# Edge lists and their ranks ahead of the self-edge histogram rounds, and the rounds split around one exchange unit

**Trace summary.** How to read it: one execution, slowest core, us unless ns; L and a number is a source line. 1 busy time by engine, 2 the same in 40 slices (tenths; PEclk the granted TensorE clock), 3 DMA queues, 4 the chain that set the end, 5 groups by cost and what they waited for, 6 DMA issues and landing times. The chain is left out here.

```text
span 5571.5 us, 58554 instructions
## 1 busy us (share of the span) xinstructions
PE 4265.3 (77%) x20740; PEld 2429.7 (44%) x20740; DVE 3213.8 (58%) x6178; ACT 1320.4 (24%) x1761; POOL 1115.3 (20%) x1132
## 2 busy tenths in 40 slices
PE   6999999994799984742995757579999565199477
PEld 2333333332578742421552436457785233055244
DVE  4666666666899963391011478688988337301136
ACT  2555455552310110110221202141101011022021
POOL 1111111110000025465014100000000635600500
PEclk9999999996876796875997877677769687599788
DMA  2000000003400010111221581341001011122138
GB/s 107 24 9 24 24 24 24 24 16 117 136 31 24 32 53 8 39 38 25 65 78 34 167 270 61 113 144 43 31 24 62 8 31 40 12 68 83 29 110 294
DMA packets 270884, 354.07 MB, mean 64 GB/s; under 512 B 35210, under 2 KB 233226, under 8 KB 269328
## 3 DMA queue, kind: packets, MB, share of 16 engines
q1 hardware_dynamic: 153936, 178.05, 9.6%
q10 hardware_dynamic: 83904, 148.92, 8.1%
q0 software_dynamic: 32768, 23.36, 2.3%
HBM read 234.87 MB, written 115.35 MB: 63 GB/s over the span
## 5 line engine op out<-in xcount | busy, mean ns | idle before, releaser
L1100 PE MATMUL l_pu<-l_tt,l_w 128*128 128x512 f32 x2048 | 1064.2, 647 | 263.4 <-ACT l_hid L1255 121.3
L1113 PE MATMUL l_pd<-l_w,l_hid 128*128 128x256 f32 x4096 | 1053.3, 401 | 17.5 <-issue 17.5
L1255 ACT ACTIVATE l_hid<-l_pu,l_b 128x512 f32<-128x512 f32 x512 | 351.1, 687 | 2376.3 <-PE l_pu L1100 1801.1
L1113 PEld LDWEIGHTS l_pd<-l_w,l_hid 128*128 128x128 f32 x4096 | 755.9, 195 | 163.3 <-issue 20.0
L370 DVE TENSOR_TENSOR at_pr<-at_ps,at_decay 128x1024 f32<-128x1024 f32 x512 | 603.5, 1216 | 194.1 <-PE at_ps L491 192.9
L1100 PEld LDWEIGHTS l_pu<-l_tt,l_w 128*128 128x128 f32 x2048 | 419.5, 208 | 596.9 <-issue 542.9
L298 ACT ACTIVATE at_ab<-at_pr 128x1024 f32<-128x1024 f32 x512 | 537.4, 1055 | 523.1 <-DVE at_pr L370 496.3
L1162 PE MATMUL l_ph<-l_one_hi,l_one_lo 128*128 128x64 bf16 x3584 | 442.9, 302 | 17.5 <-DVE l_one_hi L1465 17.5
L1162 PEld LDWEIGHTS l_ph<-l_one_hi,l_one_lo 128*128 128x128 bf16 x3584 | 440.6, 148 | 20.1 <-DVE l_one_hi L1465 19.1
L1047 POOL DMA_INDIRECT l_g<-hs_rows,l_i_src x336 | 317.6, 945 | 169.0 <-issue 105.0
L993 POOL DMA_INDIRECT slots<-l_list,l_to x288 | 280.6, 974 | 301.9 <-DVE l_to L1569 214.0
(11 more groups left out here) (326 smaller groups left out, 4725.7 us busy)
## 6 DMA issues: line engine op xcount, KB each, us to landing
l_tt<-tT ACTq DMA_DIRECT2D x132, 512.0 KB
ys<-l_yst ACTq DMA_DIRECT2D x112, 512.0 KB
l_yb<-ys SPq DMA_DIRECT2D x112, 512.0 KB, 8.8
at_xt<-in_x SPq DMA_DIRECT2D x16, 1024.0 KB, 5.3
l_xt<-x SPq DMA_DIRECT2D x32, 512.0 KB, 4.0
tT<-l_xnT ACTq DMA_DIRECT2D x32, 512.0 KB, 4.4
l_xo<-x SPq DMA_DIRECT2D x32, 512.0 KB, 5.0
x<-at_xt SPq DMA_DIRECT2D x8, 1024.0 KB, 4.3
```

What stands on the lines that cost most here:

```text
L1100: ins = pe.matmul(ps_u[q % 2][:, :], w1[:, (k // 16) % 2, c, P * q:P * q + P], tt[:, s, c, :], start=(c == 0), stop=(c == KK - 1))
L1113: ins = pe.matmul(out, hid[:, k % 2, c, P * r:P * r + P], w2[:, q % 2, c, :], start=False, stop=(c == MB - 1), skip_group_check=True)
L1255: act.activation(hid[:, k % 2, q, :], ps_u[q % 2][:, :], ACT.Gelu, bias=b1[:, k // 16, q:q + 1]).then_inc(s_act, 1)
```

**Timings so far.**

| | before |
|---|---|
| median of 3 runs (lowest to highest) | 5574.06 us (5547.04 to 5577.61) |
| the profiled execution: time, span | 5573.27 us, 5571.5 us |
| granted TensorE clock, mean | 0.832 |
| TensorE matmul busy | 4265.3 us (77%) |
| VectorE busy | 3213.8 us (58%) |
| ScalarE busy | 1320.4 us (24%) |
| GpSimd busy | 1115.3 us (20%) |

**Task.**

```python
h = (x_flat @ W_gat).reshape(M, HEADS, NUM_EXPERTS)          # M = 8192 tokens, 4 heads, 4 experts
src = jnp.concatenate([edge_index[0], loops]); dst = jnp.concatenate([edge_index[1], loops])
e = leaky_relu(a_src[src] + a_dst[dst], 0.2)
e_max = segment_max(e, dst); ee = exp(e - e_max[dst]); denom = segment_sum(ee, dst)
agg = segment_sum(h[src] * (ee / (denom[dst] + 1e-16))[:, :, None], dst) + b_gat
scores = _layernorm(agg, ln_gamma, ln_beta).reshape(M, HEADS, NUM_EXPERTS).mean(1)
topk_s, topk_i = jax.lax.top_k(scores, TOP_K); w = softmax(topk_s)
for ei in range(NUM_EXPERTS):
    g = jnp.where(topk_i == ei, w, 0.0).sum(-1)
    out = out + g[..., None] * (gelu(x @ W1[ei] + b1[ei]) @ W2[ei] + b2[ei])
```

**Change tried.** It alters the order of work in the layer block, in the programs of TensorE, ScalarE and VectorE alike. Before: seven rounds, lists, special edges' count, static ranks, leftover eights, unit. After: lists and leftover eights, static ranks, three rounds, unit, three rounds and the looped round, count. The expert steps ahead of the unit go from 14 to 8; the 6 that are left come in front of the first window. The tensors of the rank stage get memory of their own, since keys and codes must now outlive it. The number of rounds, ranks, scatters and steps stays.

```diff
+ROUNDS1 = 3
-PRE_UNIT = 14
+PRE_UNIT = 8
...
 # tensor engine
-            pe.wait_ge(s_hsb, NBLK)
-            pe.matmul(hist, zero[:, :], zero[:, 0:NT], start=True, stop=False, skip_group_check=True)
-            for r in range(ROUNDS0):
-                pre(PRE_ROUND)
-                histogram(lambda q: r * (RC // HIST) + q + 1)
-            pre(PRE_ROUND)
-            pe.wait_ge(s_round, 1)
-            n = pe.value_load(n_round[0:1, 0:1], min_val=1, max_val=SEG // 8)
-            with pe.Fori(0, n) as i:
-                histogram(lambda q: i * (RC // HIST) + (ROUNDS0 * (RC // HIST) + q + 1))
-            pe.matmul(hist, zero[:, :], zero[:, 0:NT], start=False, stop=True, skip_group_check=True).then_inc(s_loop, 1)
             pre(PRE_LISTS)
 
             for h in range(HALVES0):
...
+            pe.wait_ge(s_hsb, NBLK)
+            pe.matmul(hist, zero[:, :], zero[:, 0:NT], start=True, stop=False, skip_group_check=True)
+            for r in range(ROUNDS1):
+                pre(PRE_ROUND)
+                histogram(lambda q: r * (RC // HIST) + q + 1)
             pe.wait_ge(s_nums, 1)
             n_u = pe.value_load(n_unit[0:1, 0:1], min_val=1, max_val=MAXUNIT - UNITS0)
             pre(PRE_UNIT)
             unit_ranks(xu, n_u)
+            for r in range(ROUNDS1, ROUNDS0):
+                pre(PRE_ROUND)
+                histogram(lambda q: r * (RC // HIST) + q + 1)
+            pre(PRE_ROUND)
+            pe.wait_ge(s_round, 1)
+            n = pe.value_load(n_round[0:1, 0:1], min_val=1, max_val=SEG // 8)
+            with pe.Fori(0, n) as i:
+                histogram(lambda q: i * (RC // HIST) + (ROUNDS0 * (RC // HIST) + q + 1))
+            pe.matmul(hist, zero[:, :], zero[:, 0:NT], start=False, stop=True, skip_group_check=True).then_inc(s_loop, 1)
             pre(4 * PRE_PAIRS + 4 - at[0])
...
 # scalar engine
+            pre(PRE_LISTS)
+            pre(UNITS0)
+            pre(PRE_UNIT)
             for r in range(ROUNDS0 + 1):
                 pre(PRE_ROUND)
-            pre(PRE_LISTS)
-            pre(UNITS0)
-            pre(PRE_UNIT + 6)
+            pre(6)
             act.wait_ge(s_e0, 1)
             act.activation(ye[:, :, :, :], ym[:, :, :, :], ACT.Exp).then_inc(s_p0, 1)
...
 # vector engine: the rounds and the count go from here ...
-            for r in range(ROUNDS0):
-                def before(q):
-                    if r * EACH + q >= 2:
-                        dve.wait_ge(s_hist, r * EACH + q - 1)
-                round_of_eights(before)
...
+            with dve.Fori(0, n_b) as i:
+                steps[0] = 0
+                eights(m128, 0)
+                dve.sem_inc(s_m128, 1)
+                dve.wait_ge(s_rest, i * 16 + 16)
+                dve.sem_inc(s_go, 1)
+                dve.sem_clear(s_vec)
...
 # ... to behind the static list
+            rounds(0, ROUNDS1)
             restart()
             unit_places(xu, n_u)
             then(dve.tensor_reduce(most[:, :], base[:, :], AX.X, ALU.max))
             ceiling(windows[:, :], most[:, :], JT)
             then(dve.tensor_copy(n_win[:, :], windows[:, :]))
             dve.nop().then_inc(s_nwin, 1)
+            rounds(ROUNDS1, ROUNDS0)
+            then(dve.tensor_scalar(ia[:, 0:1], top2[:, 1:2], 7.0 - 8.0 * ROUNDS0, 8.0, ALU.add, ALU.max))
+            then(dve.tensor_scalar(n_round[:, 0:1], ia[:, 0:1], 3, None, ALU.logical_shift_right))
+            dve.nop().then_inc(s_round, 1)
+            n = dve.value_load(n_round[0:1, 0:1], min_val=1, max_val=SEG // 8)
+            restart()
+            with dve.Fori(0, n) as i:
+                steps[0] = 0
+                round_of_eights(lambda q: dve.wait_ge(s_hist, i * EACH + (ROUNDS0 * EACH + q - 1)))
+                dve.sem_clear(s_vec)
+            steps[0] = 0
+            dve.wait_ge(s_loop, 1)
+            then(dve.tensor_copy(count[:, :], hist))
```

More of the change, by code:

```diff
@@ L737, in ffn_layer @@
         yst = sb("yst", [P, 2, MTT, C])
+        with ExitStack() as loaded:
+            sb = tensors(loaded)
+            src = sb("src", [P, 2, ECH], I32)
+            dst = sb("dst", [P, 2, ECH], I32)
+        sb = tensors(ctx)
+        bits = sb("bits", [P, JT], I32)
+        pf = sb("pf", [P, LIST0])
+        pb = sb("pb", [P, LIST0], BF16)
+        line = sb("line", [P, LIST0])
+        one = sb("one", [P, 2, RANK, P], BF16)
+        hit = sb("hit", [P, RANK, P])
+        base = sb("base", [P, P])
+        slot = sb("slot", [P, LIST0])
+        off = sb("off", [P, IDX])
+        to = sb("to", [P, LIST0], I32)
+        to_u = sb("to_u", [P, IDX], I32)
+        rest = sb("rest", [P, 256])
         with ExitStack() as el:
@@ L741, in ffn_layer @@
             key = sb("key", [P, EC])
-            src = sb("src", [P, 2, ECH], I32)
-            dst = sb("dst", [P, 2, ECH], I32)
             fa = sb("fa", [P, ECH])
@@ L777, in ffn_layer @@
             sb = tensors(em)
[L778 to L788, removed]
             top = sb("top", [P, NT, GH])
@@ L1468, in _ @@
             EACH = RC // HIST
-            for k in range(2):
-                dve.wait_ge(s_tT[k], 16 * (NBLK // 2))
-            dve.wait_ge(s_iota, 16)
-            for r in range(ROUNDS0):
-                def before(q):
-                    if r * EACH + q >= 2:
-                        dve.wait_ge(s_hist, r * EACH + q - 1)
-                round_of_eights(before)
[L1477 to L1489, removed]
             codef = code[:, :].bitcast(F32)
@@ L1511, in _ @@
             dve.nop().then_inc(s_list0, 1)
+            dve.wait_ge(s_top, 1)
             dve.wait_ge(s_all, 1)
@@ L1593, in _, with rounds, before @@
                     slots_of(xa, q, to[:, IDX * q:IDX * q + IDX])
+            dve.nop().then_inc(xu["base"], 1)
             restart()
[L1595 to L1603, removed]
+            for k in range(2):
+                dve.wait_ge(s_tT[k], 16 * (NBLK // 2))
+            dve.wait_ge(s_iota, 16)
+            def rounds(begin, end):
+                for r in range(begin, end):
+                    def before(q):
+                        if r * EACH + q >= 2:
+                            dve.wait_ge(s_hist, r * EACH + q - 1)
+                    round_of_eights(before)
+            rounds(0, ROUNDS1)
             restart()
```

**Estimate beforehand.** The prediction took TensorE's order of work, not the sparse edge path, as the limit; -19 + 12 + 15 = +8 us a layer, +16 us for two layers, gave 5590 us, range 5525 to 5650.

**Outcome.** Change in run time: +0.53%.

| | before | after |
|---|---|---|
| median (lowest to highest) of 33 runs each | 5553.84 us (5528.56 to 5580.72) | 5581.45 us (5571.01 to 5603.55) |
| ratio after / before, 95% interval | | 1.0053 (1.0042 to 1.0064) |
| the profiled execution: time, span | 5573.27 us, 5571.5 us | 5574.36 us, 5572.5 us |

The change makes the kernel 0.53% slower, some 28 us, or 14 us for each of the two layer blocks. The two profiled executions hide this: that of before (5573.27 us) lies near the slow end of its runs, that of after (5574.36 us) near the fast end of its own. So the traces have to be read stage by stage.

The account below looks back on a forecast made before the run.

Parts of the forecast that it names:

- At most 15 us of idle time around the unit and some 4 us of start-up can be won: Unit's scatters and table load run beside later rounds: TensorE wins at most 15 us idle, some 4 us start-up: -19 us a layer.
- A second start costs 10 to 15 us, and 5 to 10 us more beside scatters: Rounds' second start, behind ranks: TensorE waits 10 to 15 us for VectorE's one-hot tiles, some 5 to 10 more beside scatters.
- The first start costs 5 to 10 us more, since it falls beside scatters: Rounds' first start, 8.1 us of TensorE's wait before: some 5 to 10 us more beside scatters, where engines ran under half pace.
- Nothing for the stage ahead of the ranks: Lists' stage ahead of the static ranks: the prediction's sum has no term for any TensorE wait there.
- The strongest counter-case: Rounds lose nothing beside scatters; hidden waits start the window's gathers some 30 us earlier a layer: about 5515 us.

**Why the prediction was right in its direction and short in its size.**

**What sets the end.** The forecast held that TensorE's order of work, not the sparse edge path, sets the end of a layer, since VectorE waits 248.7 us for an exponential that ScalarE issues behind 60 expert steps. This was right. With the gathers starting 21 us earlier the exponential came 3 us later; with VectorE held up by some 26 us ahead of the gathers, on the old order, the kernel took 1.0015 (0.9992 to 1.0038) of its time instead of the 1.009 that a limit in the sparse path would give, and the wait shrank to 217.8 us; and with 15 expert steps moved forward in the new order the gathers started 49 and 23 us later in the two layer blocks and the kernel was still some 65 us faster. The time, 5581.45 us, lies 9 us below the 5590 us that were forecast; but that forecast started from a median of 5574 us, so it meant +16 us, and the change cost 28. That the time lies so near is luck in part: the kernel before turned out 20 us faster over 33 runs (5553.84 us) than in the three that the forecast knew.

**The main cause.** The new order makes TensorE wait at three places of each layer block, for results that VectorE has not got ready: 17.8 us ahead of the first static rank (none before), 24.9 us ahead of the first round (8.1 us before), and 21.9 us (16.3 for a GELU of ScalarE, then 5.6 for VectorE) at the fourth round, behind the unit. Against this the idle time elsewhere around the unit fell from 27.1 us to 52.4 - 24.9 - 21.9 = 5.6 us, and that beside the gathers by 5.3 us. Sum: 17.8 + 16.8 + 21.9 - 21.5 - 5.3 = +29.7 us of idle time a layer, at nearly equal work. Filling the three places with 15 expert steps from behind took the kernel from 1.0053 to 0.9935 (0.9903 to 0.9967) of the time before. With the rounds in one block again, the unit behind them and lists and ranks still first, it took 1.0024 (1.0004 to 1.0044): the waits at the fourth round were gone, and that ahead of the first round stayed (26.6 us).

**The steps of the sum.**

- *At most 15 us of idle time around the unit and some 4 us of start-up can be won*: 21.5 us was won around the unit. Right in kind, a bit low: the 100 us that it was read from have 15.4 us of idle time, the whole stage of 153 us has 27.1.
- *A second start costs 10 to 15 us, and 5 to 10 us more beside scatters*: it cost 21.9 us. Right in the total, but not as the forecast split it. VectorE waited 14.6 us between the replacements of this round, beside the unit's scatters. An estimate from these two numbers leaves 21.9 - 14.6 = 7.3 us for the start itself. TensorE's 16.3 us for ScalarE's late GELU, which the forecast did not have, lie within the 21.9: VectorE's first one-hot tile came another 5.6 us later.
- *The first start costs 5 to 10 us more, since it falls beside scatters*: it cost 16.8 us more. Too low. VectorE's 32 replacements took 28 us (1853.5 to 1881.7) instead of 13 (1535.9 to 1548.5), 14.4 us of it waits, which began while GpSimd issued its last scatters of the list and ended 3.5 us behind them. So the scatters' share is 14 to 15 us at either start, not 5 to 10.
- *Nothing for the stage ahead of the ranks*: this is the step that failed. A term of nothing holds only if the 27 expert steps there (104 us) still cover VectorE's lists. Before, TensorE was busy for all 106.7 us of that stage, beside 91 us of VectorE's work. But the change also moves the leftover eights ahead of the ranks, and VectorE has 112 us to do there now, beside its own short waits: the stage takes 121.6 us, and TensorE is busy for 103.8 of them. Four more steps put there, and nothing else changed, brought the kernel from 1.0053 down to 1.0012 (0.9995 to 1.0028), which is most of the loss.

So the forecast had +8 us a layer, and the stages outside the static ranks have +25 us; by the measured times it is +14 us. The forecast gave a change within 0.5% a chance of 0.30 and a slower kernel beyond that 0.40; the measured 0.53% (0.42% to 0.64%) lies across that line.

**What stays open: the static ranks.** The 11 us a layer between the last two numbers lie in the static ranks or in nothing that the traces show. That stage has two lengths, 181 to 190 us and 201 to 215 us. Of the six stages in traces with the old order (the kernel before, and twice the same with VectorE held up) it took 209, 215, 202, 183, 181 and 215 us; in the four of the changed kernel 186, 185, 190 and 184; in the six of other kernels with lists first 206, 186, 188, 186, 203 and 201. The means of 201 us for the old order and 186 for the changed kernel would roughly close the account, but the last six tell that the new order does not prevent the long form. With so few of them it is not shown that the order matters here.

What is shown is its form: each of the seven long stages has one wait of VectorE of 27 to 39 us, and none of the nine short ones has a wait over 12 us. During each of the seven waits GpSimd issued its scatters back to back. VectorE in the first such stage of the kernel before (start, length, what it waited for):

```profile
2116.47 0.29 DVE L1559 TENSOR_TENSOR l_base<-l_base,l_pr 128x128 f32<-128x128 f32 x1 [36.85 <-remote]
```

and TensorE at the same moment:

```profile
2116.81 1.65 PE L1189 MATMUL l_pr<-l_base,l_first 128*128 128x384 f32 x2 [36.47 <-DVE l_base L1559]
```

Both stood idle, and GpSimd issued scatters until 2110.3 us. The two profiled executions with both stages long (the kernel before, and the one with four more steps ahead of the ranks) took 19 us more than the medians of their kernels, and the three with both short 1 to 7 us less; of the three with one long stage two took their medians and one 22 us less, so it is not the only thing that varies. The long form looks like a part of what makes one execution of the same kernel slower than another, and it is why the traces of before and after have the same span. What sets it off is open.

**The strongest counter-case** of the forecast, that the hidden waits would pay because the gathers start earlier, fell: they did start 20 us earlier, at no gain, and the rounds did lose beside the scatters.

**What to carry to other kernels.**

Where one engine runs filler work (here the expert steps) at fixed places of its program, a reordering has to move the filler too: at each place ask how long the partner engine now needs before it can release this one, and put that many steps there. Here the moved stages cost 0.5%, and 15 steps moved with them turned that into a gain of 0.65% (0.33% to 0.97%) over the kernel before. Before hiding a wait, look at what ends last at the next meeting point: here the engine that already waited 249 us there gained nothing from arriving 20 us earlier. And when the profiled executions of two kernels differ by 1 us and their medians by 28, take the account from stages and from a second trace of the same kernel, not from the spans.

**What the runs showed of the hardware.**

In these traces the other engines stand idle in places while GpSimd issues indirect DMAs back to back. In the changed kernel GpSimd issued the unit's scatters up to 2111.6 us (its last ones start at 2109.39 and 2110.66), and ScalarE stood between two GELUs:

```profile
2096.90 0.69 ACT L1264 ACTIVATE l_hid<-l_pu,l_b 128x512 f32<-128x512 f32 x1 [4.37 <-remote]
2115.24 0.69 ACT L1264 ACTIVATE l_hid<-l_pu,l_b 128x512 f32<-128x512 f32 x1 [17.65 <-remote]
```

The GELU takes 0.69 us both times. The second one's input comes from this matmul of TensorE:

```profile
2093.17 1.88 PE L1106 MATMUL l_pu<-l_tt,l_w 128*128 128x512 f32 x4
```

By the modelled end in the trace it was over at 2095.05 us, before the first of the two GELUs began, so ScalarE stood idle with its input computed. The trace has no packet of the instruction queues in this time either. Beside the window's gathers, which GpSimd issues 1.25 us apart, the same is seen at a larger scale: from 2400 to 2600 us TensorE was busy for 40 us only, and GELUs began at 2446.04 and 2482.44 and again at 2518.83 and 2555.23 us, 36.4 us apart each time. In the fourth round VectorE's replacements kept their 0.41 to 0.42 us each, but 17 times it waited ahead of one or of the load that belongs to it, up to 1.3 us. Kernel after, waits of VectorE, 2085 to 2130 us:

```profile
DVE l_key L1463 <- issue: 14.6, 17, 1.3
```

The Trainium skill, "SBUF — State Buffer", section "Terms", says that VectorE and GpSimd share one pair of SBUF ports, which one instruction locks for its whole length, and that TensorE and ScalarE have ports of their own. Whether a lock stands behind VectorE's waits no run here shows. The 17.65 us of ScalarE are longer than any one instruction in that stretch, and by that page neither ScalarE nor TensorE shares the pair, so this rule does not explain them; no run here shows what does.
